# Layer 1's VectorE round in another order with a shorter routing, and gathered expert rows weighted on ScalarE

## What was changed

The gathered rows of items 3 to 7 are multiplied by their weights by ScalarE, in place, and VectorE adds the two tiles of an item in one operation for each choice; this stands at the end of a round, one item further ahead. Routing in layer 1 reads the logits from PSUM without a copy. The matmuls that count ranks carry the sign and the offset of each choice (first choices count up from row 2048 of an expert's region, second ones down from 2047), so one operation gives the slot, and a region is 4096 rows long. The constant that is added to the variance is added inside two other operations. In layer 1's round the residual, its moments and the norm stand ahead of most of the routing; ScalarE's order follows.

```diff
-UP1 = 2 * CAP
-REG1 = 3 * CAP
+UP1 = TOK
+REG1 = 2 * TOK
...
-                o = [PG[:, 64 + t * w:64 + (t + 1) * w] for t in range(QT)]
-                oh = [m.oh[:, 2 * b + t, :, 0:EN[L]] for t in range(QT)]
-                before = m.s2[:, (b + 2) % 3, :, 0:EN[L]] if b else m.s2z[:, :, 0:EN[L]]
-                mm(o[0], m.upper[:], oh[0], start=True, stop=False, skip_group_check=True)
-                mm(o[0], m.onesb[:], before, start=False, stop=True, skip_group_check=True)
-                mm(o[1], m.upper[:], oh[1], start=False, stop=False, skip_group_check=True)
-                mm(o[1], m.onesb[:], m.s1[:, n % 2, :, 0:EN[L]], start=False, stop=True, skip_group_check=True).then_inc(sem.rank_ps, 1)
+                for k, (before, ones) in enumerate(((m.upper, m.onesb), (m.lower, m.minus))):
+                    o = [PG[:, 64 + t * w + k * E1N:64 + t * w + (k + 1) * E1N] for t in range(QT)]
+                    s2 = m.s2[:, (b + 2) % 3, k, 0:E1N] if b else m.sign[:, k, :]
+                    mm(o[0], before[:], m.oh[:, 2 * b, k, 0:E1N], start=(k == 0), stop=False, skip_group_check=True)
+                    mm(o[0], ones[:], s2, start=False, stop=True, skip_group_check=True)
+                    mm(o[1], before[:], m.oh[:, 2 * b + 1, k, 0:E1N], start=False, stop=False, skip_group_check=True)
+                    i = mm(o[1], ones[:], m.s1[:, n % 2, k, 0:E1N], start=False, stop=True, skip_group_check=True)
+                i.then_inc(sem.rank_ps, 1)
...
+            dve.memset(m.minus[:], -1.0)
+            dve.memset(m.eps[:], EPS)
+            dve.memset(m.sign[:, 0, :], float(UP1 // P))
+            then(dve.memset(m.sign[:, 1, :], -float(UP1 // P)))
+            dve.memset(m.sign[0:1, 1, :], 1.0 - float(UP1 // P))
...
+            def add_scaled(b, k):
+                if k == 0:
+                    dve.wait_ge(sem.rows_in, 2 * (b - 2))
+                else:
+                    need(at["first row"])
+                x = m.x[:, 2 * b:2 * b + 2, :]
+                i = tt(x, x, m.yl[:, b % 4, k, :, :], ALU.add)
+                if k == 0:
+                    at["first row"] = mark(i)
+                else:
+                    i.then_inc(sem.mbc_ok, 1)
+
...
-            def logits(L, b):
-                E = EN[L]
-                dve.wait_ge(sem.lg_ps, B * L + b + 1)
-                lg, src = m.lg[:, 2 * b:2 * b + 2, 0:E], PG[:, 0:2 * E].rearrange("p (t e) -> p t e", t=QT)
-                at["logits"] = mark(copy(lg, src) if L else tt(lg, src, m.bgs[:].unsqueeze(1).broadcast_to([P, QT, E]), ALU.add))
+            def logits(b):
+                dve.wait_ge(sem.lg_ps, b + 1)
+                src = PG[:, 0:2 * E0N].rearrange("p (t e) -> p t e", t=QT)
+                at["logits"] = mark(tt(m.lg[:, 2 * b:2 * b + 2, :], src, m.bgs[:].unsqueeze(1).broadcast_to([P, QT, E0N]), ALU.add))
+
+            def routed(L, b, t):
+                return PG[:, t * E1N:(t + 1) * E1N] if L else m.lg[:, 2 * b + t, :]
             def largest(L, b):
-                need(at["logits"])
-                for t in range(2 * b, 2 * b + 2):
-                    j = dve.max(m.v8[:, t, :], m.lg[:, t, 0:EN[L]])
+                if L == 0:
+                    need(at["logits"])
+                else:
+                    dve.wait_ge(sem.lg_ps, B + b + 1)
+                for t in range(QT):
+                    j = dve.max(m.v8[:, 2 * b + t, :], routed(L, b, t))
                 at["largest"] = mark(j)
             def chosen(L, b):
                 need(at["largest"])
-                for t in range(2 * b, 2 * b + 2):
-                    j = dve.max_index(m.i8[:, t, :], m.v8[:, t, :], m.lg[:, t, 0:EN[L]])
+                for t in range(QT):
+                    j = dve.max_index(m.i8[:, 2 * b + t, :], m.v8[:, 2 * b + t, :], routed(L, b, t))
                 at["chosen"] = mark(j)
...
-            def sides(b, part):
-                n, rk = B + b, m.rk[:, 2 * b:2 * b + 2, :]
-                if part == 0:
-                    need(at["ranks"])
-                    ts(m.ro[:, n % 2], rk, float(CAP), float(SKIP), ALU.is_ge, ALU.mult)
-                    at["side"] = mark(tt(m.rb[:, n % 2], rk, m.side[:, 0, :, :], ALU.mult))
-                else:
-                    need(at["side"])
-                    at["side"] = mark(tt(m.rb[:, n % 2], m.rb[:, n % 2], m.side[:, 1, :, :], ALU.add))
-
             def slots(L, b):
-                n, tiles = B * L + b, slice(2 * b, 2 * b + 2)
-                dst, idx = m.slot[:, tiles, :], m.i8[:, tiles, 0:2]
-                if L == 0:
-                    need(at["ranks"])
-                    stt(dst, idx, float(REG0), m.rk[:, tiles, :], ALU.mult, ALU.add).then_inc(sem.slot_ok, 1)
-                else:
-                    need(at["side"])
-                    then(stt(m.slf[:, n % 2], idx, float(REG1), m.rb[:, n % 2], ALU.mult, ALU.add))
-                    tt(dst, m.slf[:, n % 2], m.ro[:, n % 2], ALU.add).then_inc(sem.slot_ok, 1)
+                tiles = slice(2 * b, 2 * b + 2)
+                need(at["ranks"])
+                stt(m.slot[:, tiles, :], m.i8[:, tiles, 0:2], float([REG0, REG1][L]), m.rk[:, tiles, :], ALU.mult,
+                    ALU.add).then_inc(sem.slot_ok, 1)
...
             def add_mean(L, b):
                 need(at["add"])
-                at["add mean"] = mean_variance(1, B * L + b)
-
-            def variance(L, i):
-                v, p = halves(i), (i + 3) % 2
-                need(max(at["add mean"] if on(i - 1) else 0, at["fresh mean"] if on(i + 3) else 0))
-                ts(m.ve[:, v, p, :], m.mv[:, v, p, :, 1], EPS, None, ALU.add).then_inc(sem.var_ok, 1)
+                mean_variance(1, B * L + b)
             def newton(L, i):
                 v, p = halves(i), (i + 3) % 2
-                ve, g, u, tv, r = (x[:, v, p, :] for x in (m.ve, m.g, m.u, m.t, m.rs))
+                g, u, tv, r = (x[:, v, p, :] for x in (m.g, m.u, m.t, m.rs))
                 dve.wait_ge(sem.guess_ok, 12 * L + i + 4)
-                then(tt(u, g, g, ALU.mult))
-                then(stt(tv, u, -0.5, ve, ALU.mult, ALU.mult))
+                then(stt(u, g, -0.5, g, ALU.mult, ALU.mult))
+                then(stt(tv, m.mv[:, v, p, :, 1], EPS, u, ALU.add, ALU.mult))
                 then(stt(r, tv, 1.5, g, ALU.add, ALU.mult))
...
+            def second_iteration(L, i):
+
+                done_, add, scored, query, fresh, then_fresh = i - 2, i - 1, i + 1, i + 2, i + 3, i + 4
+                if on(add):
+                    inverse_sums(1, add)
+                    divide(1, add)
+                if on(done_):
+                    largest(1, done_)
+                    chosen(1, done_)
+                if on(add):
+                    residual(1, add)
+                if on(scored):
+                    maximum(1, scored, 0)
+                if on(add):
+                    add_moments(1, add)
+                    add_mean(1, add)
+                if on(done_):
+                    one_hot(1, done_)
+                if on(scored):
+                    maximum(1, scored, 1)
+                if on(done_):
+                    tally(1, done_)
+                    running(1, done_)
+                if on(query):
+                    bias_query(query)
+                if on(scored):
+                    maximum(1, scored, 2)
+                if on(query):
+                    rest_query(1, query)
+                if i <= B:
+                    newton(1, i)
+                if on(query):
+                    low_query(1, query)
+                if on(add):
+                    rows_out(1, add)
+                if on(scored):
+                    maximum(1, scored, 3)
+                if on(done_):
+                    own_ranks(1, done_)
+                    rank_sums(1, done_)
+                if on(fresh):
+                    shifts(1, fresh)
+                if on(done_):
+                    slots(1, done_)
+                if on(then_fresh):
+                    add_scaled(then_fresh, 0)
+                    add_scaled(then_fresh, 1)
+                    fresh_moments(1, then_fresh)
+                    fresh_mean(1, then_fresh)
...
-            steps(1, order, first=0)
+            add_scaled(3, 0)
+            add_scaled(3, 1)
+            fresh_moments(1, 3)
+            fresh_mean(1, 3)
+            steps(1, [(second_iteration, None)], first=0)
...
-                act.wait_ge(sem.var_ok, 12 * L + i + 4)
-                fn(m.ln[:, v, p, :], m.ve[:, v, p, :], ACT.Ln).then_inc(sem.a_step, 1)
+                act.wait_ge(sem.var_ok, 2 * B * L + min(i + 4, B) + max(i, 0))
+                fn(m.ln[:, v, p, :], m.mv[:, v, p, :, 1], ACT.Ln, bias=m.eps[:, 0:1]).then_inc(sem.a_step, 1)
...
+            def scale_rows(L, b, k):
+                if k == 0:
+                    act.wait_ge(yl_in[b % 4], 64 * (b // 4 + 1))
+                for t in range(QT):
+                    y = m.yl[:, b % 4, k, t, :]
```

(140 more changed lines are left out.)

## The program it belongs to

```python
x = x + xattn0(layernorm(x), ctx)      # 16 heads of 8, 64 keys
x = x + ffn0(layernorm(x))             # 16 experts of 256, two per token, relu
x = x + xattn1(layernorm(x), ctx, ctx, pad_mask, subsq_mask)
x = x + ffn1(layernorm(x))             # 8 experts of 512, gelu

# ffn1: the two largest of 8 probabilities; first choices are counted before second ones
for k in range(2):
    oh = one_hot(idx[:, k], E)
    pos = cumsum(oh, axis=0) - 1 + counts
    keep = (oh == 1) & (pos < 256)
    counts = counts + sum(keep)
    combine += w[:, k] * keep
out = sum over e of combine[:, e] * (gelu(x @ W1[e] + b1[e]) @ W2[e] + b2[e])
```

## Where the time went without the edit

| what | value |
|---|---|
| time, median of 3 | 385.14 us (383.43 to 389.31) |
| profiled execution | 381.76 us, span 379.9 us |
| TensorE busy | 263.6 us (69%) |
| VectorE busy | 239.9 us (63%) |
| ScalarE busy | 182.0 us (48%) |
| GpSimd busy | 155.9 us (41%) |
| chain that ended last | TensorE 38%, VectorE 32%, issue 8%, DMA 7% |

### Profiler output for the unedited kernel

How to read it: one execution, slowest core, us unless ns; L and a number is a source line. 1 busy time by engine, 2 the same in 40 slices (tenths; PEclk the granted TensorE clock), 3 DMA queues, 4 the chain that set the end, 5 groups by cost and what they waited for, 6 DMA issues and landing times.

```text
span 379.9 us, 7615 instructions
## 1 busy us (share of the span) xinstructions
PE 263.6 (69%) x2100; PEld 194.2 (51%) x2100; DVE 239.9 (63%) x962; ACT 182.0 (48%) x507; POOL 155.9 (41%) x183
## 2 busy tenths in 40 slices
PE   2417539888876999778989768878788522999200
PEld 1305326665553887677878434545444211899200
DVE  6857837888887676765777468988887750011161
ACT  2122426666544666555678346555655220655050
POOL 8931000344444640335700477144435562145460
PEclk9857969999999999999999989999999855999855
DMA  5274994647593344325534436334453002211191
GB/s 131 57 126 102 203 237 118 192 147 214 149 267 127 100 116 105 103 65 146 149 91 117 119 84 201 99 113 118 119 154 111 31 30 69 64 36 35 60 262 44
DMA packets 70745, 45.74 MB, mean 120 GB/s; under 512 B 8801, under 2 KB 67182, under 8 KB 70704
## 3 DMA queue, kind: packets, MB, share of 16 engines
q1 hardware_dynamic: 66416, 37.62, 38.7%
q0 software_dynamic: 3584, 7.18, 6.3%
q10 hardware_dynamic: 704, 0.46, 0.5%
HBM read 21.93 MB, written 15.62 MB: 99 GB/s over the span
## 4 chain that ended last, share of the span: by engine, by line
PE 38%; DVE 32%; issue 8%; DMA 7%; SPq 6%; ACT 5%; POOL 2%; DVEq 0%; ACTq 0%; POOLq 0%
PE ps L759 8%; PE ps L768 7%; DVE mx L947 5%; PE ps L827 4%; PE ps L836 3%; SPq L413 3%; DVE x L955 3%; DVE xl L1153 3%; DVE st L960 2%; PE ps L749 2%; PE ps L565 2%; PE ps L668 1%; DMA qst<-ql 1%; DVE x L1122 1%; PE ps L583 1%
## 5 line engine op out<-in xcount | busy, mean ns | idle before, releaser
L1645 POOL DMA_INDIRECT xs<-xl,slot x32 | 32.1, 1002 | 62.2 <-DVE slot L1107 54.9
L1571 ACT ACTIVATE hT<-ps,b 128x128 f32<-128x128 f32 x124 | 38.7, 364 | 24.2 <-PE ps L759 24.0
L1672 POOL DMA_INDIRECT hT<-ys,yrow x32 | 32.2, 1007 | 40.8 <-DVE yb L1342 23.1
L1659 POOL DMA_INDIRECT xs<-xl,slot x32 | 31.6, 988 | 41.1 <-DVE slot L1111 33.8
L947 DVE TENSOR_REDUCE mx<-ps 128x8 bf16<-128x512 f32 x64 | 43.0, 681 | 7.9 <-PE ps L583 7.7
L1516 ACT ACTIVATE pT<-ps 128x512 f32<-128x512 f32 x64 | 37.1, 593 | 20.9 <-PE ps L618 20.1
L759 PE MATMUL ps<-xbT,w1b 128*128 128x128 f32 x248 | 40.0, 284 | 6.5 <-ACT xbT L1460 4.3
L768 PE MATMUL ps<-w,hT 128*128 x248 | 40.3, 285 | 0.6 <-ACT hT L1571 0.3
L759 PEld LDWEIGHTS ps<-xbT,w1b 128*128 128x128 f32 x248 | 32.7, 192 | 12.0 <-issue 5.8
L583 PE MATMUL ps<-kst,qst 128*128 128x128 bf16 x256 | 25.0, 230 | 15.3 <-DVE kst L875 7.4
L768 PEld LDWEIGHTS ps<-w,hT 128*128 128x128 f32 x248 | 32.5, 191 | 3.8 <-issue 3.2
(11 more groups left out here) (220 smaller groups left out, 611.0 us busy)
## 6 DMA issues: line engine op xcount, KB each, us to landing
w<-in_L_ffn_W SPq DMA_DIRECT2D x24, 256.0 KB
xb<-xs SPq DMA_DIRECT2D x62, 64.0 KB, 2.3
ys<-yb SPq DMA_DIRECT2D x14, 256.0 KB, 2.3
qst<-qh SPq DMA_DIRECT2D x48, 64.0 KB, 2.7
qst<-qm SPq DMA_DIRECT2D x32, 64.0 KB, 2.7
xs<-hT SPq DMA_DIRECT2D x4, 512.0 KB, 5.3
w<-in_L_ffn_W SPq DMA_DIRECT2D x16, 128.0 KB
ys<-hT SPq DMA_DIRECT2D x4, 512.0 KB, 6.1
```

The lines of the kernel that those rows point to most:

```text
L1571: i = fn(m.h0[:, J % 2, g * P:(g + 1) * P], [PT_[0], PT_[1], PO][J % 3][:, g * P:(g + 1) * P], ACT.Relu, bias=m.b1_0[:, bass.ds(e, 1), g])
L1645: pool.indirect_dma_start(xs0[b // SPLIT], bass.IndirectOffsetOnAxis(ap=m.slot[:, 2 * b + t, k:k + 1], axis=0), m.xl[:, b % 2, 0, t, 0:D], ...
L1659: pool.indirect_dma_start(xs1, bass.IndirectOffsetOnAxis(ap=m.slot[:, 2 * b + t, k:k + 1], axis=0), xl[:, k, t, :], None, bounds_check=E1N ...
L1672: pool.indirect_dma_start(m.yl[:, b % 4, k, t, :], None, ys0[b // SPLIT], bass.IndirectOffsetOnAxis(ap=m.yrow[:, 2 * b + t, k:k + 1], axis=0),
```

## Forecast, written ahead of the run

VectorE was taken to pace layer 1's first five rounds, with TensorE's busy time as the near floor. 7.5 us from those rounds plus 2.5 us from later rounds and the last routing made 10 us: 375 us, range 368 to 381.

## On the chip

The edit cost 2.9% of the run time.

| | before | after |
|---|---|---|
| time, median of 4 | 384.69 us (383.43 to 389.31) | 396.95 us (394.27 to 400.55) |
| profiled execution | 381.76 us, span 379.9 us | 395.97 us, span 394.2 us |
| TensorE busy | 263.6 us | 268.9 us |
| VectorE busy | 239.9 us | 232.3 us |
| ScalarE busy | 182.0 us | 187.9 us |

The changed kernel takes 1.029 of the time (95% interval 1.021 to 1.037). Ratios leave disturbed executions out and medians do not, so the two need not agree to the last tenth.

The account below looks back on a forecast made before the run.

Parts of the forecast that it names:

- shorter rounds: First five rounds of layer 1: an estimated 1.5 us less per round, 7.5 us for five.
- shorter tail: Rounds after the first five of layer 1 and the shorter last routing: 2.5 us gained.
- the rounds after these end on the residual and the norm, which no longer wait behind the routing: Rounds after layer 1's first five: with the shorter last routing, 2.5 us gained.
- sets the pace: First five rounds of layer 1: VectorE, busy 9.07 of 10 us, determines how long a round takes.
- six small operations: VectorE, per full round: logits copy, four of the slots and the variance go, 0.16 us each, 0.9 us.
- the cheaper additions: VectorE, per full round: four weighted additions, 1.3 us, become two two-tile additions of 0.46 us each, saving 0.4 us.
- The rival that was named: Five rounds: ScalarE's scalings delay TensorE 1.2 us each, VectorE's gain comes to nothing, 391 us; chance of slower 0.04.
- The floor: Full rounds of layer 1: TensorE's busy time, about 9.5 us of 10.9, lets a round settle at 9.3 to 9.5 us.
- The size of the removed work: VectorE, per full round: 0.4 us from additions and 0.9 us from about six small operations.
- that of the scalings: ScalarE gains four scalings, an estimated 1.2 us a round, inside its idle 3.9 of 10 us.
- The four extra small matmuls: TensorE's added small matmuls, whose cost was put at nil.

## Afterwards

### Why the prediction was wrong

**What was forecast.** 375 us, faster, from 7.5 us of shorter rounds and 2.5 us of a shorter tail. Measured were 396.95 us, 12 us slower.

**The main cause.** The new order of layer 1's round makes VectorE write the normed rows ahead of the last maximum of the scores and of the routing's own ranks. That does two things. TensorE turns (transposes) the maxima only after both, and its weighted values and turned outputs stand behind that in its own order, so this stretch of TensorE (2.7 to 4.9 us) now runs while VectorE has little or nothing left to do, and the next round's reciprocal, with which VectorE begins to divide the weighted values, waits for it: VectorE's idle time ahead of its eight reciprocals rose from 3.8 to 20.0 us. And the norm comes earlier in the round, closer to the slots of the item two before; it may overwrite that item's rows only when their scatter has landed, and waited 2.9 us for it in the changed kernel, 6.4 us once the first wait was cut. (Of the 2.9 us, 2.0 fell on one scatter that took 6.3 us to land instead of some 2.3; with the first wait cut, two more waits, of 2.3 and 1.8 us, followed landings of 2.3 and 2.9 us.) With the maximum and the ranks ahead of the norm the kernel took 391.7 us, with four row buffers instead of two 393.1 us, and with both 386.1 us, the time before within 0.4%. With the old order and all else of the change kept it took 386.6 us. Taken as ratios to the time before, that is 1.004 against 1.029: the order carries about 9.5 of 11 us, and the two waits are how. TensorE also ran at a lower clock there: from the fourth norm to the last the granted clock was 0.85 in the changed kernel and 0.95 before. How the loss divides between the waits and the lower clock was not separated.

**The step that failed first: "the rounds after these end on the residual and the norm, which no longer wait behind the routing".** This counted what moves forward and not what moves back. The residual and the norm did come earlier in their round, but the last maximum went behind them, and TensorE's part of the next round hangs on it. The forecast's 2.5 us of gain for these rounds and the last routing became a loss of 9.7 us between the fourth item's norm and the last (2.1 us late, then 11.8 us late). The last routing did not get shorter either: from the last norm to the landing of the last scatter it took 14.4 us instead of 13.3; with the old order, 12.9. In rounds with gathered rows the additions and the moments of a new item fill most of the gap (1.2 us idle), which is why the loss sits in the rounds after them; there TensorE idles as well, and its granted clock in the first such gap was 0.72.

The Trainium skill says of these queues, in Perfetto Trace Analysis, section Tensor Engine Instruction (MATMUL, LD_WEIGHTS), that VectorE, ScalarE and GpSimd are strict FIFOs and that TensorE has a limited reorder, in which it can pull weight loads ahead of matmuls. The trace agrees for TensorE: in the fourth of the changed kernel's rounds from norm to norm the last exponential was ready at 272.90 us, and the weighted values, which need it and no maximum, began at 274.55, behind the turning of the maxima.

**The step that failed second: VectorE "sets the pace", so work taken from it comes off the round.** It was busy 9.07 of 10 us, and the six small operations and the cheaper additions did go: 7.6 us less busy time in the whole kernel, the additions of a round 0.85 us instead of 1.3, as forecast. But with the old order and this shorter work VectorE was busy 51.0 us between the first norm of layer 1 and the last, 4.6 us less than before, and the stretch took 66.1 us, where it had taken 66.3. The first three rounds, from one item's norm to the next, lasted 10.3, 10.5 and 10.4 us where the forecast had 9.3 to 9.5; before, they lasted 11.2, 10.9 and 10.9, so 1.7 us did come back, 0.6 us a round instead of 1.5. The fourth lasted 12.0 us instead of 10.4 and took that away again. TensorE's granted clock was 0.86 in it, and 1.00 before; it fell in the same round of two other kernels with the shorter work. That the clock alone made this round longer was not tested. VectorE's wait for ScalarE's guess of the inverse root rose from 2.2 to 6.2 us and its wait for the query product from 0.3 to 2.3 us. Read from these waits, the round is one loop through VectorE, ScalarE and TensorE in turn, and an operation that is not in that loop, or is followed by a wait for another engine, gives little or nothing back when it goes; no run took single operations away to show it. The trace before had a sign of this: in the fourth of these rounds, which the forecast counted among those that VectorE paces, its chain of waits left VectorE from 270.92 to 275.18 us for TensorE:

```profile
270.26 0.61 DVE xl L1153 x2
270.92 0.44 PE ps L668 x2
...
274.47 0.71 PE ps L565 x2
275.21 0.50 DVE qf L1064
```

Even with the maximum and the ranks moved back, four row buffers and the first scalings later, the kernel took 384.0 us, 0.3% less than before, a difference within its interval, and VectorE still waited 9.9 us ahead of its reciprocals. That the work was worth 2.6% was wrong apart from the order.

**The rival that was named** was ScalarE's scalings delaying the weighted values by 1.2 us a round, 391 us in all. The kernel did end slower, but for another reason: the scalings do take 1.3 to 1.4 us an item, but they stayed in the run with the old order, which took 386.6 us. They did hold up the start of layer 1, where TensorE waited 5.1 us for a copy that stood behind them. Moving them later cut that to 0.5 us, but 3.8 us came back as a wait for VectorE's next maximum, and the time fell by 0.5%, with overlapping intervals.

**Right.** The size of the removed work, and nearly that of the scalings. The floor was not contradicted: the shortest full rounds, with the maximum and the ranks moved back, took 9.9 and 10.1 us, above the 9.5 us that TensorE's busy time had given. The four extra small matmuls cost nothing that shows: TensorE was busy 51.2 us between the first norm and the last with the old order, and 51.0 before.

**Left open.** In every trace with the changed code layer 0's last norm came 1.4 to 3.8 us later than in the one trace of the kernel before (139.2 to 141.7 against 137.85 us). That one execution was 2.9 us below its kernel's median, so how much of this is the change was not settled; no run was made on it.

### What to carry to other kernels

When stages are reordered on one in-order engine, list what every other engine waits for from it, and price what moves back as well as what moves forward: the operation that releases another engine's long stretch belongs ahead of work that nobody waits for. An engine that is busy nine tenths of the time need not set the pace; see whether the round is a loop through several engines, and count only operations that lie on it. And when a producer moves earlier, look at the buffer that it overwrites: the slack of a double buffer may be no more than the time by which it moved.

### What the runs showed of the hardware

- A scatter of 256 rows for both choices goes out as four indirect transfers that GpSimd starts 1.3 us apart. Where a chain of waits shows it, the last one landed 2.2 to 2.4 us after its start and once 2.9 us, but 6.3 us after it in the changed kernel (at 290.95 us) and 5.9 us with the maximum moved, both times while SyncE had just started six loads of the last experts' weights; that the loads are the reason was not tested. In the Trainium skill, DMA: Bandwidth & Descriptors, section Anatomy of one DMA — SWDGE (gpsimd) path, the fixed cost of a transfer is about 2.0 us, most of it the receipt of the last write; the landings of 2.2 to 2.4 us agree, the 6.3 us do not follow from that fixed cost.
- TensorE's clock fell in a round without a long wait. With the old order one round lasted 12.0 us although TensorE never waited longer than 1.2 us in it. Busy time by stretch of that run, the round ahead and the stretch of low clock:

```profile
265.00:276.00 11.00, 8.59 (x80) 5.39 (x81) 9.60 (x41) 6.59 (x16) 5.01 (x7) 1.00 0.41 111
...
278.00:283.00 5.00, 4.93 (x32) 3.44 (x30) 2.91 (x13) 1.81 (x5) 2.50 (x4) 0.66 0.48 142
```

TensorE was busy 4.93 of 5 us there at a granted clock of 0.66, and VectorE waited for it, 0.7 us for scores and 1.2 us for the query product; in the round ahead the granted clock was 1.00. The same round of the kernel before, and of the run with the old order and the first scalings later:

```profile
270.00:281.00 11.00, 8.49 (x77) 5.29 (x77) 8.81 (x42) 6.57 (x16) 4.75 (x7) 1.00 0.43 115
...
274.00:286.00 12.00, 9.99 (x80) 6.32 (x81) 7.90 (x33) 6.30 (x15) 4.37 (x7) 0.86 0.39 100
```

In the kernel before TensorE had waited 1.1 us at the start of this round as well, and the clock did not fall. What brought it down stays open.
